# Scaling half of each edge batch on ScalarE instead of VectorE in a graph layer

### What does this kernel compute?

```python
xn = _layernorm(x)
h = (xn @ W).reshape(N, HEADS, HEAD_DIM)
e = leaky_relu(a_src[src] + a_dst[dst])
alpha = softmax of e over the edges of each dst
msg = alpha[:, :, None] * h[src]
out = segment_sum(msg, dst)
x = x + out + bias + mix(xn)
x = x + experts(_layernorm(x))
```

### What does the change do?

DVE multiplies only chunks 0 and 1 of a batch by the weights. Chunks 2 and 3 are multiplied on ACT, in 8 activations of 128 x 64 (chunk by head), each a copy with the edge's weight as a scale that is read per partition. ACT's signal `s_wc` now comes after the last of these. ACT therefore waits for the batch's gathers, handles batch b in the step in which DVE does (before: b + 2), and in stage one its edge work stands ahead of the squares of the step, not at its end.

```diff
+KA = 2
@@ ScalarE
                 m = b * SB * TE
-                A_.copy(gb[u][:, :, D:ACOL], wm[:, m:m + SB * TE, :]).then_inc(s_wc, 1)
+                A_.copy(gb[u][:, :, D:ACOL], wm[:, m:m + SB * TE, :])
+
+            def scaled_messages(b):
+
+                u = b % NBUF
+                m = b * SB * TE
+                act.wait_ge(s_gg[u], 16 * SB * TE * (b // NBUF + 1))
+                for k in range(KA, SB * TE):
+                    for h in range(GH):
+                        v = gb[u][:, k, h * GD:(h + 1) * GD]
+                        ins = A_.activation(v, v, ACT.Copy, scale=wm[:, m + k, h:h + 1])
+                ins.then_inc(s_wc, 1)
 
             def edge_columns(step):
                 for b in edges(step):
-                    if b + 2 < NBT:
-                        weight_columns(b + 2)
+                    weight_columns(b)
+                    scaled_messages(b)
@@ the steps of stage one on ScalarE
                 if 0 <= t - 1 < NT:
                     norms(t - 1)
+                if step > S_BULK:
+                    edge_columns(step)
                 if t < NT:
                     squares(t)
@@
                     act.wait_ge(s_we, 1)
-                    weight_columns(0)
-                    weight_columns(1)
-                edge_columns(step)
@@ VectorE
-                    v = gb[u][:, :, 0:D].rearrange("p k (h c) -> p k h c", c=GD)
-                    V.tensor_tensor(v, v, over(wm[:, m:m + SB * TE, 0:GH], GD), ALU.mult).then_inc(s_msg, 1)
+                    v = gb[u][:, 0:KA, 0:D].rearrange("p k (h c) -> p k h c", c=GD)
+                    V.tensor_tensor(v, v, over(wm[:, m:m + KA, 0:GH], GD), ALU.mult).then_inc(s_msg, 1)
```

### Where does the old version spend its time?

The page is one execution under the profiler, slowest core; times in us unless marked ns, Lnnn a source line. Parts: engine busy times, 40 slices in busy tenths (PEclk is TensorE's granted clock), DMA queues, the critical chain, the costliest instruction groups (busy, mean ns, idle before and its releaser), DMA issues.

```text
span 1518.3 us, 24321 instructions
## 1 busy us (share of the span) xinstructions
PE 1233.8 (81%) x7992; PEld 874.3 (58%) x7993; DVE 908.1 (60%) x1754; ACT 389.7 (26%) x1065; POOL 734.2 (48%) x630
## 2 busy tenths in 40 slices
PE   3789965765777776989999997535699999999995
PEld 2545532433444454445545454325699999999994
DVE  8598778688999986556556665585532233323331
ACT  1300021311111110433333331123133333333331
POOL 1070060122888887777777777480133333333331
PEclk9899967777899878999999999655799999999998
DMA  5544472520222223333333333584112222222223
GB/s 179 192 157 160 147 240 70 194 70 25 68 69 77 73 81 94 101 115 112 98 111 111 114 99 115 178 327 170 39 30 40 36 35 35 38 38 35 35 37 102
DMA packets 67562, 153.61 MB, mean 101 GB/s; under 512 B 12961, under 2 KB 41558, under 8 KB 66262
## 3 DMA queue, kind: packets, MB, share of 16 engines
q0 software_dynamic: 32640, 75.27, 19.5%
q1 hardware_dynamic: 33766, 76.74, 14.4%
q10 hardware_dynamic: 1072, 0.53, 0.1%
HBM read 131.76 MB, written 23.92 MB: 103 GB/s over the span
## 4 chain that ended last, share of the span: by engine, by line
PE 50%; POOL 19%; DVE 17%; issue 7%; DMA 5%; ACT 1%; DVEq 0%; POOLq 0%; ACTq 0%
POOL arena L841 18%; PE ps L1511 13%; PE ps L1521 13%; PE ps L1226 5%; PE ps L1167 4%; DVE arena L1777 3%; DMA arena<-dl_d 2%; DMA arena<-h_d,tables 2%; PE ps L1176 1%; PE ps L1415 1%; PE ps L1427 1%; PE ps L1255 1%; PE ps L1134 1%; PE ps L1373 1%; DMA h_d<-arena 1%
## 5 line engine op out<-in xcount | busy, mean ns | idle before, releaser
L841 POOL DMA_INDIRECT arena<-h_d,tables x440 | 513.1, 1166 | 282.8 <-issue 129.5
L1226 PE MATMUL ps<-arena 128*128 128x264 f32 x880 | 252.0, 441 | 83.2 <-DVE acc L1786 67.1
L1226 PEld LDWEIGHTS ps<-arena 128*128 128x128 f32 x880 | 183.0, 218 | 145.2 <-issue 76.1
L886 POOL DMA_INDIRECT sum_d<-acc,tables x56 | 88.9, 1588 | 254.9 <-DVE acc L2148 252.3
L1511 PE MATMUL ps<-acc 128*128 128x128 f32 x1792 | 211.7, 277 | 0.0
L1511 PEld LDWEIGHTS ps<-acc 128*128 128x128 f32 x1792 | 207.1, 194 | 0.1
L1521 PE MATMUL ps<-arena,acc 128*128 x896 | 202.5, 379 | 0.0
L1801 DVE TENSOR_TENSOR arena<-arena 128x1024 f32<-128x1024 f32 x110 | 134.2, 1220 | 77.7 <-DMA arena<-h_d,tables 77.5
L1521 PEld LDWEIGHTS ps<-arena,acc 128*128 128x128 f32 x896 | 166.0, 190 | 20.3
L1042 ACT ACTIVATE arena<-ps 128x1024 f32<-128x1024 f32 (+1 forms) x112 | 98.4, 930 | 246.4 <-PE ps L1415 246.4
L1096 ACT ACTIVATE acc<-ps,b_s 128x128 f32<-128x128 f32 x448 | 128.1, 369 | 122.5 <-PE ps L1511 122.5
(11 more groups left out here) (363 smaller groups left out, 1388.5 us busy)
## 6 DMA issues: line engine op xcount, KB each, us to landing
arena<-dl_d SPq DMA_DIRECT2D x22, 640.0 KB, 5.0
arena<-lo_d SPq DMA_DIRECT2D x16, 784.0 KB, 4.5
arena<-h_d,tables POOLq DMA_INDIRECT x440
arena<-in_w SPq DMA_DIRECT2D x4, 1664.0 KB, 12.3
arena<-in_w SPq DMA_DIRECT2D x4, 1632.0 KB, 22.7
arena<-hi_d SPq DMA_DIRECT2D x16, 343.0 KB, 5.1
h_d<-arena SPq DMA_DIRECT2D x25, 128.0 KB, 1.7
sum_d<-res SPq DMA_DIRECT2D x5, 640.0 KB, 4.6
```

The source lines that it names most:

```text
L841: pool.indirect_dma_start(gb[u][:, k, 0:D], None, h_d, bass.IndirectOffsetOnAxis(tsrc[:, j:j + 1], 0)).then_inc(s_gg[u], 16)
L886: pool.indirect_dma_start(sum_d, bass.IndirectOffsetOnAxis(pidx[:, j:j + 1], 0), ys[j % 2], None, compute_op=ALU.add).then_inc(s_fy, 16)
L1226: last = MM(ps[:, 6 + s, 0:ACOL], oh[b % OB][:, m, :], gb[u][:, m, :], start=(k == 0), stop=(k == TE - 1))
```

### How fast was the old version?

| | |
|---|---|
| median of three runs | 1518.95 us (1516.53 to 1519.6) |
| the profiled execution, its own time | 1520.11 us |
| its span | 1518.3 us |
| PE, PEld busy | 1233.8, 874.3 us |
| DVE, ACT, POOL busy | 908.1, 389.7, 734.2 us |
| edge batches, first gather of the steady run to the last | 377.4 to 967.7 us |

### Did it help?

Run time went down by 1.5%.

The changed kernel takes 1494.58 us (median of four runs, 1492.92 to 1495.94), the kernel before 1519.16 in the same comparison. The ratio is 0.9845 with a 95% interval of [0.983, 0.986], so the change is worth about 24.6 us. The forecast was 1498.0, in a range of 1488 to 1513.

What follows compares the result with a forecast made beforehand. POOL's unbroken gathers bound the edge phase, PE close behind. POOL saves 27 us, then PE is last: mix from 600 plus 348 (331.5 work, 12 and 4 waits) ends at 948, not 970; 22 us off 1520.1 gives 1498, range 1488 to 1513.

Steps and rivals of the forecast that it cites:

- Stage one's ring: Stage one: 13.3 us chain of waits between PE's sums, DVE's products and the accumulate, without the message multiply.
- steps 1 and 4: Stage one: halving the multiply to 0.68 us gains the ring nothing; ACT's 4.6 us of edge work before squares delays nothing.
- step 2: POOL's gathers: stretch by the message multiply falls from 36.6 to 9 us, so POOL's run gets 27 us shorter.
- step 3: ACT: eight activations a batch, 0.25 us apart, take 2.1 us; bounds 1.1 and 4.1 us.
- steps 5 and 6: Mix: PE waits for ACT some 3 us in single-batch steps, 12 us in ten two-batch steps.
- PE then becomes the last: Mix: with POOL 27 us sooner, PE ends the phase: start at 600, plus 348, gives 948 instead of 970 us.
- rival A: Edge phase: POOL stays the limit, PE's waits fall into spare time, whole 27 us show: 1490 to 1493; chance 0.2.
- The mix begins 7 us sooner: Start of the mix: the last four batches before it go at some 3.5 us each, so it starts at 600.
- step 7: ACT's squares behind gathers cost PE up to 2 us in single steps; 246.4 us idle pays for 139 us scaling.
- B: POOL's gathers: the stretch moves instead of going, POOL's 590 us stay: 1517 to 1521 us; chance 0.08.
- C: ACT: activations 0.37 us apart, 3.0 us a batch, eat part of the gain: 1507 to 1515 us; chance 0.15.
- D: Mix: ACT becomes the limit, from about 0.41 us apart on; at 0.495, 1559 us; chance 0.07.

Runs made afterwards that it cites:

- experiment 1: Kernel before with ACT's new order and wait for gathers, DVE still multiplying all four chunks: 1514.07 us against 1517.25, ratio 0.9991.
- the repeat: The changed kernel measured once more, without edits, against the kernel before: 1493.72 us, ratio 0.9853.
- Experiment 2: The changed kernel without ACT's eight scaling activations, chunks 2 and 3 summed unscaled: 1491.35 us, ratio 0.9842 to the kernel before.
- experiment 3: Changed kernel without ACT's scaling, plus a one-operand DVE sum ahead of the half multiply: 1490.99 us, ratio 0.9832 to the kernel before.
- experiment 4: Kernel before with DVE's message multiply cut into two (1507.1 us, ratio 0.9938) or four (1501.76 us, 0.9906), ACT as before.
- before's repeat: The kernel before measured and profiled once more, no edit: 1515.51 us.
- experiment 5: Changed kernel with all four chunks scaled on ACT, 16 activations a batch, no DVE multiply: 1537.69 us, ratio 1.015 to the kernel before.
- e9_split4: Kernel before with DVE's message multiply cut into four of one chunk each, ACT as before: 1501.76 us, ratio 0.9906.

### Why the prediction held, and where it did not

The time (1498 against 1494.6) and the cause (shorter multiplies hold up fewer gathers) were right. Two terms were wrong, POOL's stretch (27 us forecast, 20.0 measured) and PE as the last engine (which took 5 of these 27 away again), and they almost cancel: that the time came so close is partly luck.

1. **Stage one's ring** (steps 1 and 4): right. ACT's edge work stands ahead of the squares as forecast. The step shown takes 13.4 us, and experiment 1, with ACT's new order and wait, is no slower.
2. **POOL's stretch** (step 2): right in kind, too large in size. 36.6 us became 14.0 (14.8 in the repeat), not 9, and 2.4 us came back at the pair products (0.9 between the two repeats), so POOL's run lost 20.0 us (23.6 in the repeat) where the forecast said 27. Taking 0.54 us from each of 97 hits treats the hits as given, but the gathers that follow are shifted. The count of L1796, equal in size, was the other support, and it has no wait for gathers ahead of it, as L1812 has. Whether that makes the difference was not tried. The rule that spoke against the change (the Trainium skill, "SBUF — State Buffer", section "Who interferes with whom") would have left 0 us. Experiments 3 and 4 contradict it for these gathers: same DVE time with a one-operand sum keeps the gain, and seams alone give a good part of it.
3. **The price of the activations** (step 3): 2.02 us for eight, forecast 2.1. The row nearest in kind, L1096 at 0.26 apart, was the right one to take; measured 0.24.
4. **PE's waits** (steps 5 and 6): 12 us forecast in ten two-batch steps, 14.7 measured in 14 waits, 1.20 us in the one shown, where 0.9 to 1.4 was said.
5. **"PE then becomes the last"** (the sum): this step failed. Experiment 2 takes those waits away and the time stays. PE had slack, because in the kernel before it waited, behind DVE, for the same gathers: of those 16.9 and 8.2 us 5.5 and 1.1 are left, and the 14.7 us of waits for ACT took their place; the sum added its waits for ACT to its work as if each moved the end. The true sum is rival A's with a smaller term: POOL's 20.0 us, 1.8 less from the last gather to the last sum, 1.0 after it. That is 1520.1 - 22.8 = 1497.3, and the 3.4 us of the earlier start, which are not the change's, make 1493.9, which is the profiled execution's time.
6. **The mix begins 7 us sooner**: from the run's start to the first squares 222.6 us, where it was 229.7, so 7.1. But before's repeat has 225.0, and how much of the 7 is the change's is open between about 2 and 7.
7. **ACT in the line of gathers** (step 7): right, as far as it goes. ACT's wait for PE at the squares fell from 246.4 us to 67.5, and that pays for the scaling.

Rivals: B fell with the first count, C and D with the 0.24 us; experiment 5 shows that with sixteen activations a batch ACT would have been the limit. A named the right engine, but its 1490 to 1493 rested on the full 27 us.

### What carries over to other kernels?

Where a chain of gathers sets the end, look for what DVE runs at the moment each gather starts. Here a long product of two SBUF operands was paid a second time in the gathers, and three seams in it, which cost 0.2 us of DVE time a batch, gave back more than half of what moving the work gave. A wait that appears on another engine costs nothing as long as the chain has no pause: take the suspected wait away, or look whether the chain still runs without one, before adding it to a sum. And a chain that is freed runs into the next ring (here stage one's): 34.6 us of shorter gathers became 38.9 us of idle time before them.

### What had not been expected of the hardware

- A gather is held up by a product of two SBUF operands that already runs when it starts, to 0.82 us after that one's end. Where a product begins later than 0.05 us after the gather's start and none ran at it, 101 gathers of the kernel before took at most 0.96 us.
- A seam mostly ends it: with two multiplies back to back the gather ended 0.82 us after the first (experiment 4). But seven gathers were held through all four multiplies of e9_split4.
- A DVE operation with one of its operands in PSUM does not hold up a gather. Of 66 gathers of the kernel before that start while an accumulate (L1786) runs, 61 take 0.94 to 0.96 us; the other five start in its last 0.04 us, when the multiply behind it already runs too.
- A sum over one operand (128 x 440, 0.605 us) does not hold up a gather that starts 0.05 us after it, nor 31 others that start while it runs: 0.94 or 0.95 us (experiment 3).
- Activations of 64 columns with a scale read per partition follow each other at 0.24 us, though one alone takes 0.337; no row of the kernel before had that form, and the forecast took 0.25 from the nearest.
